# Choice of experts in three pieces, ranks four steps later, stack loads moved beside the attends

## Chip, cores and metric

The kernel runs on one core of one Trainium2 chip. The metric is the device time of one execution in microseconds (us); lower is better. The time before is 1074.1 us, the median of three runs (1072.29 to 1075.88).

## What is computed

One transformer layer over 16 sequences of 512 tokens with 128 features, float32. Cut to what matters:

```
Q      = x @ Wq.T                      # 16 heads of 8
latk   = x @ Wk_down.T                 # 64 latent features, the same for all heads
logits = (Q[h] @ q_to_latent[h]) @ latk.T / 8, causal
ctx    = softmax(logits) @ (x @ Wv_down.T)
x      = layernorm(x + concat_h(ctx @ v_up[h]) @ Wout.T)
top 2 of 8 experts by x @ w_gate, weights by softmax over the two
y      = sum over the two of weight * (silu(x @ w1[e]) * (x @ w3[e])) @ w2[e]
out    = layernorm(x + y)
```

## The kernel before, in words

The program has two stages. The **attention stage** goes through 16 batches (one sequence each), by hand-written order on each engine and with semaphores alone between the engines. A step `b` has four quads (`g` = 0 to 3, four heads each), and a quad has ten units `k` = 0 to 9. In a unit TensorE (PE) computes a block of scores for the row maxima of a later quad (`max_bank`, line 713, with its causal mask in `mask_bank`, lines 738 and 740) and a block of scores for the softmax of this quad (`score_unit`, line 688). At the units 4, 5, 7 and 9 it also multiplies the previous quad's probabilities with the values (`attend`, line 765). A place in a step is written (quad, unit) below.

- ScalarE (ACT) takes the exponential of each unit's scores (line 972). Two banks hold scores, so unit `k` of PE waits for the exponential of unit `k`-2.
- VectorE (DVE) reduces each pair of max banks to block maxima (line 1195, 1.22 us, five in a quad, `m` = 0 to 4). Two pairs of banks exist, so PE's units 2m, 2m+1 wait for the reduction two pairs earlier. In quad 2 the five reductions are the last of the next batch; `row_max` is combined behind them (lines 1347 to 1351), and the maxima of the batch after next begin at quad 3.
- POOL (GpSimd) clears the future in the probabilities (`clear_future`, line 584, five in a quad), and behind some of these it issues other work.
- SyncE (SP) has the queue of most DMAs. Its order in a step: heads of quad 2 of the batch before, six stores of the bf16 parts of q and k for batch b+2 (`store_part`, line 402), heads of quad 3, then `load_heads` (denominators and numerators, lines 424, 426), `store_recip` (line 413, and behind its landing line 416, which spreads the reciprocals over the partitions), heads of quads 0 and 1 of this batch, and six small loads of row maxima into the q stack (line 492).

Around each step other batches' work is threaded. `far` is b+2: its x is transposed and projected in quads 0 and 1, split in three bf16 parts that are stored to DRAM, and read back by ACT's queue as `q_stack` and `k_stack` (`load_stack`, line 944, two DMAs of 384 KB for each stack). The first max bank of `far`, at (3, 0) of step b, waits for all four. `prev` is b-1: its denominators are inverted by DVE (`invert_denominators`, line 1274), its heads are normalised by POOL (`normalize_heads`, line 612, behind `clear_future` (3, 1)), and PE projects them at (3, 7) (`project_out`, line 808). `done` is b-2: after its first layernorm DVE chooses two experts for each token in `choose_largest`, `choose_index`, `choose_mark` (lines 1125 to 1149), PE counts ranks (`count_ranks`, lines 791 to 797), DVE turns them into row numbers (`rank`, `place_rows`, `place_shares`, lines 1155 to 1188), and POOL scatters the tokens to DRAM with eight indirect DMAs (`scatter`, line 627).

For the first twelve batches (chunk 0), `plan` makes the list of expert jobs; SP stores eight tiles of padding behind the experts' rows (`store_padding`, line 431) once `plan(0, 0)` has given the places.

The **expert stage** then runs 144 jobs of 128 rows (two matrix products each) and ends with the sum and the second layernorm. It starts when the last batch is attended; the choice of the last two batches and their ranks are threaded into its first 37 jobs at places of their own, which the change leaves alone.

The places that the change moves are conditions in `step` of each engine, such as:

```
if (g, k) in ((1, 4), (2, 0)) and far.exists:      # ACT
    load_stack(far, g - 1)
if (g, k) == (1, 9) and done.exists:               # PE
    count_ranks(done)
```

Of the kernel before, what the change touches and what calls it, by code (L numbers as in the profile page):

```python
# [66 lines left out]
def build(nc, hidden, Wq, Wk_down, Wv_down, q_to_latent, v_up, Wout, w_gate, w1, w3, w2, out):  # L67
# [45 lines left out]
    with ctx:  # L113
# [270 lines left out]
        def _(sp):  # L384
# [65 lines left out]
            def step(b):  # L450
# [29 lines left out]
                if b.num == B - 1:  # L480
                    sp.wait_ge(s_padi, 1)
                    for x in range(X):
                        store_padding(0, x)
# [3 lines left out]
                if nxt.exists:  # L487
                    for p in range(PARTS):
                        sp.wait_ge((s_nm0, s_nm1, s_nmp)[p], nxt.num + 1)
                        for e in range(2):  # L490
                            at = HALF * e + MAX_ROW + p
                            sp.dma_start(q_stack[nxt.buf][at:at + 1].rearrange("o g (i t) -> o (g i) t", i=TT),
                                         max_parts[G * TT * e:G * TT * (e + 1), p, :]).then_inc(s_nmd[nxt.buf], 16)

# [30 lines left out]
            for u in range(RB):  # L525
                sp.wait_ge(s_o[u], 16 * len(range(u, B, RB)))

        @block.gpsimd
        def _(pool):
# [35 lines left out]
            def step(b):  # L565
                prev, far, done = b.plus(-1), b.plus(2), b.plus(-2)
# [3 lines left out]
                def clear_future(g, v):  # L570
# [15 lines left out]
                    place = TRI * g + v - (TRI * QUADS - TT * TOP)  # L586
                    if place >= 0 and done.exists:
                        scatter(done, place)
# [73 lines left out]
        def _(pe):  # L662
# [148 lines left out]
            def small(b, g, k):  # L811
# [28 lines left out]
                if (g, k) == (1, 9) and done.exists:  # L840
                    count_ranks(done)
# [91 lines left out]
        def _(act):  # L933
# [29 lines left out]
            def step(b):  # L963
                prev, nxt, far, done = b.plus(-1), b.plus(1), b.plus(2), b.plus(-2)
                for g in quads_of(b):
                    ob, og = (b, g - 2) if g >= 2 else (b.plus(-1), g + QUADS - 2)
                    for k in range(EB):
# [27 lines left out]
                        if (g, k) in ((1, 4), (2, 0)) and far.exists:  # L995
                            load_stack(far, g - 1)
# [12 lines left out]
                        if (g, k) == (1, 8) and done.exists:  # L1009
                            make_odds(done)  # L1010
# [80 lines left out]
        def _(dve):  # L1091
# [202 lines left out]
            def step(b):  # L1294
                prev, nxt, far, done = b.plus(-1), b.plus(1), b.plus(2), b.plus(-2)
                for g in quads_of(b):
                    mb, mg = (b.plus(1), g + 1) if g + 1 < QUADS else (b.plus(2), 0)
                    ob, og = (b, g - 2) if g >= 2 else (b.plus(-1), g + QUADS - 2)
                    for m in range(MB):
# [10 lines left out]
                        if (g, m) == (1, 2) and done.exists:  # L1310
                            choose_largest(done)
                            choose_index(done)
                            choose_mark(done)
                        if (g, m) == (2, 0) and done.exists:
                            rank(done)
                        if (g, m) == (2, 1) and done.exists:
                            place_rows(done)
                            place_shares(done)
                        if (g, m) == (2, 2) and prev.exists:
# [151 lines left out]
```

## Time and profile before

| | |
|---|---|
| median of three runs | 1074.1 us (1072.29 to 1075.88) |
| the profiled execution's own time | 1076.56 us |
| its span in the trace | 1074.8 us |
| PE busy / weight loads | 885.3 us (82%) / 455.5 us |
| DVE busy | 732.5 us (68%) |
| ACT busy | 614.5 us (57%) |
| POOL busy | 547.2 us (51%) |
| mean granted TensorE clock | 0.911 of full |
| attention stage, first exponential to last attend | 74.8 to 766.1 us |
| expert stage | 766.9 to 1074.8 us |

How to read it: the profile was taken of one execution, of which the runs' median is another. Busy time of an engine is an average over stages. A granted clock of 1.0 is 2.4 GHz, of 0.5 is 1.2 GHz, and a value between is the mean over a stretch that had both. "Idle before" in a timeline row is the time in which that engine had nothing before the instruction, and the name behind the arrow is what ended it. SPq and ACTq are the DMA issues on the queues of SyncE and ScalarE.

### The profile page before, as it was taken

What the parts mean: (1) busy time and instruction counts of PE and PEld (TensorE: products, weight loads), DVE (VectorE), ACT (ScalarE), POOL (GpSimd) and SP (SyncE); (2) the same over time, 40 slices, a digit from 0 to 9 for tenths busy, and PEclk for the clock granted to TensorE, in tenths of its full rate; (3) what the DMA queues carried; (4) which work ended last, traced back from release to release, by engine and by line L of the source; (5) the groups of instructions that cost most, each with busy time, mean ns of one, the idle gap of its engine ahead of it and who ended that gap; (6) DMA issues with size and microseconds to landing.
All of it is one profiled execution on the core that took longest, in us unless ns stands there. A gap on an engine that the chain in (4) does not pass through costs nothing.

```text
span 1074.8 us, 23478 instructions
## 1 busy us (share of the span) xinstructions
PE 885.3 (82%) x7527; PEld 455.5 (42%) x7527; DVE 732.5 (68%) x1788; ACT 614.5 (57%) x1371; POOL 547.2 (51%) x714
## 2 busy tenths in 40 slices
PE   3568888889898888898988988888799999999870
PEld 1233334344343443343443434432366556666540
DVE  2475768887878788868887788765365645557753
ACT  1115657566566575655765666557455545555865
POOL 3103333564646545646465465464365775557642
PEclk9857989999889899988998989888999999999985
DMA  4435259364463554635636445111322332226545
GB/s 111 100 76 128 88 117 263 111 158 128 114 142 123 132 144 118 155 106 125 150 124 137 124 115 142 58 62 57 104 82 67 85 105 83 80 73 185 159 125 156
DMA packets 123446, 126.71 MB, mean 118 GB/s; under 512 B 22940, under 2 KB 103330, under 8 KB 120256
## 3 DMA queue, kind: packets, MB, share of 16 engines
q1 hardware_dynamic: 110528, 83.11, 26.9%
q10 hardware_dynamic: 4096, 25.17, 12.3%
q0 software_dynamic: 8704, 16.93, 4.7%
q8 instruction: 65, 1.06, 0.4%
q14 instruction: 53, 0.43, 0.1%
HBM read 59.66 MB, written 65.75 MB: 117 GB/s over the span
## 4 chain that ended last, share of the span: by engine, by line
PE 50%; DVE 11%; DMA 11%; ACT 9%; POOL 8%; issue 7%; SPq 3%; ACTq 1%; DVEq 0%; POOLq 0%
PE attn L765 10%; PE maxs L888 9%; DVE part_max L1195 7%; PE maxs L713 5%; PE score L906 5%; ACT probs L972 4%; PE score L688 4%; PE misc L830 4%; POOL expert_rows L627 3%; DMA denom<-heads 3%; DMA heads<-heads_out 3%; POOL probs L584 2%; PE maxs L899 2%; PE misc L808 2%; DMA parts_k<-k_parts 2%
## 5 line engine op out<-in xcount | busy, mean ns | idle before, releaser
L972 ACT ACTIVATE probs<-score 128x512 f32<-128x512 f32 x640 | 364.3, 598 | 269.2 <-PE score L688 257.4
L1195 DVE TENSOR_REDUCE part_max<-maxs 128x8 f32<-128x1024 f32 x320 | 386.9, 1219 | 151.4 <-PE maxs L740 148.1
L584 POOL TENSOR_SCALAR_AFFINE_SELECT probs<-probs 128x512 f32<-128x512 f32 (+1 forms) x320 | 175.6, 549 | 337.1 <-ACT probs L972 335.3
L688 PE MATMUL score<-q_stack,k_stack 51*128 51x512 bf16 (+3 forms) x1024 | 255.5, 318 | 28.3 <-ACT probs L972 22.2
L713 PE MATMUL maxs<-k_stack,q_stack 48*128 48x512 bf16 (+3 forms) x1024 | 226.2, 325 | 48.1 <-DVE part_max L1195 33.8
L765 PE MATMUL attn<-probs,v_aug 128*32 128x512 f32 (+3 forms) x2048 | 215.1, 496 | 3.7 <-DVE heads_out L1304 2.1
L653 POOL DMA_INDIRECT expert_results<-q_stack,res_to x144 | 141.8, 985 | 104.6 <-issue 53.1
L713 PEld LDWEIGHTS maxs<-k_stack,q_stack 48*128 48x128 bf16 x1024 | 73.7, 98 | 213.8 <-issue 116.3
L738 PE MATMUL maxs<-ahead,rows_of 64*128 64x256 bf16 (+1 forms) x640 | 159.9, 270 | 0.0
L888 PE MATMUL maxs<-w,k_stack 128*128 x288 | 154.2, 618 | 1.1 <-ACT k_stack L1024 1.0
L627 POOL DMA_INDIRECT expert_rows<-image,row_i x128 | 126.2, 986 | 26.2 <-issue 25.0
L740 PE MATMUL maxs<-ahead,rows_of 64*128 64x128 bf16 (+1 forms) x640 | 131.5, 216 | 0.0
L688 PEld LDWEIGHTS score<-q_stack,k_stack 51*128 51x128 bf16 x1024 | 70.8, 95 | 83.4 <-ACT probs L972 73.5
L1028 ACT ACTIVATE k_stack<-maxs 128x256 f32<-128x256 f32 x144 | 55.2, 383 | 64.0 <-PE maxs L888 63.8
L906 PE MATMUL score<-w2s,k_stack 128*128 x576 | 90.6, 281 | 0.0
L1366 DVE TENSOR_TENSOR k_stack<-k_stack,maxs 128x256 f32<-128x256 f32 x144 | 60.5, 420 | 38.4 <-ACT k_stack L1028 36.9
L906 PEld LDWEIGHTS score<-w2s,k_stack 128*128 128x128 f32 x576 | 77.6, 196 | 1.4 <-issue 1.2
L1034 ACT ACTIVATE q_stack<-score,rows 128x128 f32<-128x128 f32 x144 | 52.8, 368 | 43.0 <-PE score L906 40.4
L899 PEld LDWEIGHTS maxs<-ident,k_stack 128*128 128x128 f32 x288 | 40.8, 144 | 81.8 <-issue 42.5
L740 PEld LDWEIGHTS maxs<-ahead,rows_of 64*128 64x128 bf16 x640 | 63.0, 103 | 25.1 <-issue 7.9
L1363 DVE CAST res_to<-rows 128x1 uint32<-128x1 f32 x144 | 21.8, 151 | 71.6 <-PE maxs L888 67.8
L738 PEld LDWEIGHTS maxs<-ahead,rows_of 64*128 64x128 bf16 x640 | 60.9, 100 | 6.0 <-issue 2.4
(159 smaller groups left out, 1063.8 us busy)
## 6 DMA issues: line engine op xcount, KB each, us to landing
heads<-heads_out SPq DMA_DIRECT2D x64, 256.0 KB
q_stack<-parts_q ACTq DMA_DIRECT2D x32, 384.0 KB, 5.5
k_stack<-parts_k ACTq DMA_DIRECT2D x32, 384.0 KB, 6.6
rows<-expert_rows SPq DMA_DIRECT2D x144, 65.0 KB
probs<-expert_results SPq DMA_DIRECT2D x32, 256.0 KB, 3.5
parts_q<-q_parts SPq DMA_DIRECT2D x16, 384.0 KB, 2.5
parts_k<-k_parts SPq DMA_DIRECT2D x16, 384.0 KB, 2.5
x<-_attn_hidden_states_dram SPq DMA_DIRECT2D x16, 256.0 KB, 3.1
```

Source lines behind the costliest of these rows:

```text
L584: pool.affine_select(out=blocks, in_=blocks, compare_op=ALU.is_ge, fill=0.0, base=0, pattern=pattern, channel_multiplier=-1).then_inc(s_tr ...
L627: pool.indirect_dma_start(out=xs_dram, out_offset=bass.IndirectOffsetOnAxis(ap=row_i[:, i, j:j + 1], axis=0), in_=image[:, i, j, :], in_of ...
L653: pool.indirect_dma_start(out=y_dram, out_offset=bass.IndirectOffsetOnAxis(ap=res_to[:, u:u + 1], axis=0), in_=res[:, u, :], in_offset=Non ...
L688: return pe.matmul(bank[:, c0:c0 + T - P * j], ks[lo:lo + R, HP * g + pr, P * j:P * j + P], qs[lo:lo + R, HP * g + pr, P * j:T], start=sta ...
L713: pe.matmul(bank[:, c0:c0 + P * (i + 1)], qs[lo:lo + MAX_ROW, HP * g + pr, P * i:P * i + P], ks[lo:lo + MAX_ROW, HP * g + pr, 0:P * (i + 1 ...
L738: pe.matmul(cols, rows_of[lo:lo + HALF, 0], ahead[lo:lo + HALF, 0:n], start=False, stop=True, skip_group_check=True)
L740: last = pe.matmul(cols[:, :, HALF:P], rows_of[lo:lo + HALF, 1], ahead[lo:lo + HALF, 0:n, 0:HALF], start=False, stop=True, skip_group_chec ...
L765: last = pe.matmul(attn[CT * q:CT * (q + 1), P * j:T], v_aug[:, b.buf, v0:v0 + CT], src, start=j == 0, stop=j == TT - 1)
L888: pe.matmul(psH[:, v, :], rowsT[:, n % TR, :], w13[:, bass.ds(expert[n], 1), :].rearrange("p o f -> p (o f)"), start=True, stop=True).then ...
L906: last = pe.matmul(psY[:, v, 0:E], hidT[:, v, c, :], w2_rows[:, :, c, :].rearrange("p o e -> p (o e)"), start=c == 0, stop=c == FC - 1)
L972: act.activation(probs[:, g % 2, k, :], score[:, k % 2], ACT.Exp).then_inc(s_exp, 1)
L1195: dve.tensor_reduce(part_max[:, kind, :, at:at + 4], maxs[:, (g * MB + m) % 2].rearrange("p c (i t) -> p c i t", t=P), AX.X, ALU.max)\
```

## The change

- DVE: the choice of batch `done` was one piece behind the reduction (1, m=2). Now `choose_largest` stands behind (1, 2), `choose_index` behind (1, 3) and `choose_mark` behind (1, 4).
- PE: `count_ranks` goes from (1, 9) to (2, 3), four units later. ACT's `make_odds` goes from (1, 8) to (2, 0).
- DVE: `rank` from (2, m=0) to (2, 1), `place_rows` from (2, 1) to (2, 2), `place_shares` from (2, 1) to (2, 3), and `invert_denominators` from (2, 2) to (2, 4).
- POOL: the eight scatters stood behind slots 12 to 19 of the step (a slot is 5g + v). Now six stand behind slots 14 to 19, and the last two behind slots 0 and 1 of the next step.
- ACT: the q stack is loaded behind the exponential (1, 7) instead of (1, 4), the k stack behind (1, 9) instead of (2, 0). PE attends in units 7 and 9.
- SP: the padding of chunk 0 is stored at the end of step 14 instead of in step 15.

```diff
@@ SP, step @@
-                if b.num == B - 1:
-                    sp.wait_ge(s_padi, 1)
-                    for x in range(X):
-                        store_padding(0, x)
                 if b.exists:
                     store_heads(b, 0)
                     store_heads(b, 1)
...
+                if b.num == B - 2:
+                    sp.wait_ge(s_padi, 1)
+                    for x in range(X):
+                        store_padding(0, x)
@@ POOL, step @@
+        FIRST_SCATTER = 14
-                    place = TRI * g + v - (TRI * QUADS - TT * TOP)
-                    if place >= 0 and done.exists:
-                        scatter(done, place)
+                    slot = TRI * g + v
+                    if slot >= FIRST_SCATTER and done.exists:
+                        scatter(done, slot - FIRST_SCATTER)
+                    if slot < TT * TOP - (TRI * QUADS - FIRST_SCATTER) and late.exists:
+                        scatter(late, TRI * QUADS - FIRST_SCATTER + slot)
@@ PE @@
-                if (g, k) == (1, 9) and done.exists:
+                if (g, k) == (2, 3) and done.exists:
                     count_ranks(done)
@@ ACT @@
-                        if (g, k) in ((1, 4), (2, 0)) and far.exists:
-                            load_stack(far, g - 1)
+                        if (g, k) in ((1, 7), (1, 9)) and far.exists:
+                            load_stack(far, int(k == 9))
-                        if (g, k) == (1, 8) and done.exists:
+                        if (g, k) == (2, 0) and done.exists:
                             make_odds(done)
@@ DVE @@
                         if (g, m) == (1, 2) and done.exists:
                             choose_largest(done)
+                        if (g, m) == (1, 3) and done.exists:
                             choose_index(done)
+                        if (g, m) == (1, 4) and done.exists:
                             choose_mark(done)
-                        if (g, m) == (2, 0) and done.exists:
+                        if (g, m) == (2, 1) and done.exists:
                             rank(done)
-                        if (g, m) == (2, 1) and done.exists:
+                        if (g, m) == (2, 2) and done.exists:
                             place_rows(done)
+                        if (g, m) == (2, 3) and done.exists:
                             place_shares(done)
-                        if (g, m) == (2, 2) and prev.exists:
+                        if (g, m) == (2, 4) and prev.exists:
                             invert_denominators(prev)
```

The order of DVE in quad 1 and the start of quad 2 of a middle batch, before (`part_max` is the reduction of a pair of max banks):

```order
L1128 COPY logits<-misc 128x32 [waits logits_ready]
L1131 MAX top<-logits 128x8 [waits choice_step]
L1131 MAX top<-logits 128x8 x3
L1138 TENSOR_TENSOR gap<-top 128x4 [waits choice_step]
L1140 MAX_INDEX top_at<-top,logits 128x8 x4
L1147 CAST top_f<-top_at 128x8 [waits choice_step]
L1149 TENSOR_TENSOR chosen_bf<-iota_x,top_f 128x64 [waits choice_step]
L1195 TENSOR_REDUCE part_max<-maxs 128x2x4 [waits scores_for_max_ready] x3
L1159 TENSOR_TENSOR row_of<-misc,next_row 128x32 [waits ranks_ready]
```

And now:

```order
L1132 COPY logits<-misc 128x32 [waits logits_ready]
L1135 MAX top<-logits 128x8 [waits choice_step]
L1135 MAX top<-logits 128x8 x3
L1199 TENSOR_REDUCE part_max<-maxs 128x2x4 [waits scores_for_max_ready]
L1142 TENSOR_TENSOR gap<-top 128x4 [waits choice_step]
L1144 MAX_INDEX top_at<-top,logits 128x8 x4
L1199 TENSOR_REDUCE part_max<-maxs 128x2x4 [waits scores_for_max_ready]
L1151 CAST top_f<-top_at 128x8 [waits choice_step]
L1153 TENSOR_TENSOR chosen_bf<-iota_x,top_f 128x64 [waits choice_step]
L1199 TENSOR_REDUCE part_max<-maxs 128x2x4 [waits scores_for_max_ready] x2
```

One reduction now stands between each two pieces of the choice.

The order of ACT from the q load to quad 2, before (`probs<-score` is the exponential of a unit; "x4" is four units in a row):

```order
L972 ACTIVATE probs<-score 128x512 [waits scores_ready]
L944 DMA q_stack<-parts_q 48x4096 [waits scores_ready,stacks_cleared2,q_parts_stored2]
L944 DMA q_stack<-parts_q 48x4096
L972 ACTIVATE probs<-score 128x512 [waits scores_ready] x4
L954 ACTIVATE odds<-gap 128x4 [waits gap_made]
L972 ACTIVATE probs<-score 128x512 [waits scores_ready]
L972 ACTIVATE probs<-score 128x512 [waits scores_ready,quad_attended]
L944 DMA k_stack<-parts_k 48x4096 [waits scores_ready,stacks_cleared2,k_parts_stored2]
L944 DMA k_stack<-parts_k 48x4096
L972 ACTIVATE probs<-score 128x512 [waits scores_ready]
L1002 ACTIVATE heads_out<-attn 128x512 [waits heads_stored2,quad_attended]
```

And now:

```order
L976 ACTIVATE probs<-score 128x512 [waits scores_ready] x4
L948 DMA q_stack<-parts_q 48x4096 [waits scores_ready,stacks_cleared2,q_parts_stored2]
L948 DMA q_stack<-parts_q 48x4096
L976 ACTIVATE probs<-score 128x512 [waits scores_ready] x2
L948 DMA k_stack<-parts_k 48x4096 [waits scores_ready,stacks_cleared2,k_parts_stored2]
L948 DMA k_stack<-parts_k 48x4096
L976 ACTIVATE probs<-score 128x512 [waits scores_ready,quad_attended]
L958 ACTIVATE odds<-gap 128x4 [waits gap_made]
L976 ACTIVATE probs<-score 128x512 [waits scores_ready]
```

Between the two loads stood four exponentials of quad 1, the odds and two more exponentials. Now two exponentials stand there, and the k load is ahead of quad 2's first one.

## Rows read from the trace of the kernel before

**Rows 1.** Stretches: from:to, length, busy us of PE, PEld, DVE, ACT, POOL, clock, DMA
```profile
162.90:684.20 521.30, 449.46 (x4668) 209.40 (x4665) 417.98 (x865) 325.91 (x637) 279.31 (x395) 0.93 0.52 136
378.20:421.30 43.10, 36.73 (x394) 17.14 (x390) 35.90 (x75) 27.14 (x53) 23.58 (x34) 0.96 0.50 134
421.30:466.20 44.90, 38.73 (x388) 18.15 (x389) 33.95 (x71) 27.14 (x53) 23.08 (x33) 0.89 0.50 128
509.50:550.70 41.20, 34.87 (x391) 17.02 (x389) 34.78 (x74) 27.14 (x53) 23.40 (x33) 1.00 0.53 138
766.90:1074.80 307.90, 257.46 (x1360) 170.46 (x1360) 174.41 (x669) 177.41 (x527) 181.69 (x181) 0.93 0.38 108
```

**Rows 2.** Waits of the whole run: engine, line, releaser: us, times, longest
```profile
PE misc L808 <- POOL headsT L612: 14.7, 10, 2.8
...
PE misc L791 <- DVE chosen_bf L1149: 9.4, 13, 0.7
```

**Rows 3.** Timeline of batch 7, VectorE: start, us, instruction, idle before
```profile
394.35 1.22 DVE L1195 TENSOR_REDUCE part_max<-maxs 128x8 f32<-128x1024 f32 x1 [1.38 <-PE maxs L740]
...
397.45 3.58 DVE L1195 TENSOR_REDUCE part_max<-maxs 128x8 f32<-128x1024 f32 x3
...
401.64 1.22 DVE L1195 TENSOR_REDUCE part_max<-maxs 128x8 f32<-128x1024 f32 x1 [0.31 <-PE maxs L740]
...
406.49 0.55 DVE L1274 RECIPROCAL rden<-denom 128x64 f32<-128x64 f32 x1 [0.43 <-DMA denom<-heads]
...
410.40 1.23 DVE L1195 TENSOR_REDUCE part_max<-maxs 128x8 f32<-128x1024 f32 x1
```

**Rows 4.** Timelines of ScalarE in batches 0, 1 and 7
```profile
98.48 0.60 ACT L972 ACTIVATE probs<-score 128x512 f32<-128x512 f32 x1 [2.27 <-DMA parts_k<-k_parts]
...
142.26 0.60 ACT L972 ACTIVATE probs<-score 128x512 f32<-128x512 f32 x1 [3.24 <-issue]
...
395.47 1.08 ACT L972 ACTIVATE probs<-score 128x512 f32<-128x512 f32 x2 [0.60 <-PE score L688]
...
399.69 0.78 ACTq L944 DMA_DIRECT2D k_stack<-parts_k  x2
400.52 0.60 ACT L972 ACTIVATE probs<-score 128x512 f32<-128x512 f32 x1 [0.51 <-PE score L688]
```

**Rows 5.** Timelines at the start, ScalarE's queue and PE
```profile
22.25 0.91 ACTq L944 DMA_DIRECT2D q_stack<-parts_q  x2
...
35.47 0.62 PE L713 MATMUL maxs<-k_stack,q_stack 48*128 48x512 bf16 x2 [13.33 <-DMA k_stack<-parts_k]
```

**Rows 6.** Timeline of batch 1, PE, first unit of quad 3
```profile
151.59 0.39 PE L713 MATMUL maxs<-k_stack,q_stack 48*128 48x512 bf16 x1
```

**Rows 7.** Batch 7: SyncE timeline, landing of line 416, PE timeline
```profile
408.82 0.51 SPq L416 DMA_DIRECT2D rden_all<-recip  x1
...
DMA to landing us min/median/max: 3.0/3.3/3.4
...
416.27 1.13 PE L808 MATMUL misc<-woutT,headsT 128*128 128x128 f32 x8 [1.17 <-POOL headsT L612]
```

**Rows 8.** Timelines of VectorE in batches 8 and 10
```profile
449.83 0.55 DVE L1274 RECIPROCAL rden<-denom 128x64 f32<-128x64 f32 x1 [1.11 <-DMA denom<-heads]
...
453.24 1.22 DVE L1195 TENSOR_REDUCE part_max<-maxs 128x8 f32<-128x1024 f32 x1
...
540.27 1.23 DVE L1195 TENSOR_REDUCE part_max<-maxs 128x8 f32<-128x1024 f32 x1
```

**Rows 9.** Stretches: last quad of batches 8 and 10, columns as in rows 1
```profile
453.20:466.20 13.00, 12.34 (x91) 5.38 (x89) 7.96 (x11) 4.69 (x9) 7.82 (x10) 0.61 0.35 110
540.20:550.70 10.50, 8.28 (x90) 4.17 (x88) 8.54 (x12) 4.72 (x10) 8.82 (x11) 1.00 0.37 113
```

**Rows 10.** Batch 15: timelines of POOL and of SyncE
```profile
756.51 1.27 POOL L612 TENSOR_TENSOR headsT<-numer,rden_all 128x512 f32<-128x512 f32 x1
...
748.53 8.04 SPq L431 DMA_DIRECT2D expert_rows<-padding  x8
```

More of the change, by code:

```diff
@@ L565, in step @@
             def step(b):
-                prev, far, done = b.plus(-1), b.plus(2), b.plus(-2)
+                prev, far, done, late = b.plus(-1), b.plus(2), b.plus(-2), b.plus(-3)
                 if isinstance(b.num, int) and 0 < far.num < STACK:
```

## Prediction

> **What bounds the kernel now.** I read the stretches first. The expert stage takes 307.9 us from 766.9 on, and nothing in it changes. The twelve middle batches (2 to 13) take 521.3 us, 43.4 each, at a mean clock of 0.93 [rows 1]. Batches of the same work differ: 41.2 us at clock 1.00 (batch 10), 43.1 at 0.96 (batch 7), 44.9 at 0.89 (batch 8). So what the kernel pays for a pause of PE is the pause and what a lower clock adds behind it.
>
> The waits say who holds PE up: in 13 batches the rank count waits for the last piece of the choice, 9.4 us in all (0.7 each), and in 10 batches line 808 waits for POOL's normalised heads, 14.7 us [rows 2].
>
> The timeline of VectorE in batch 7 shows why the first is not simply to be won [rows 3]. From the reduction (1, 2) at 394.35 to the first reduction of quad 3 at 410.40 DVE stands 16.05 us, with idle time of only 0.31 (before (2, 1)) and 0.43 (before the reciprocal). DVE is the bound of quad 2, and the change takes no work from it. ScalarE's timeline shows two things [rows 4]. In batch 7 the two issues of the k load take its queue for 0.78 us, and the exponential (2, 1) comes 0.51 us late. In batches 0 and 1 the k load must wait until the k parts are stored, and ACT stands still for 2.27 and 3.24 us.
>
> **The change, part by part.** Against the profiled execution's own 1076.56 us (span 1074.8, 1.8 around it), which is 2.5 above the runs' median of 1074.1.
>
> *Choice in pieces, ranks later.* The same VectorE instructions and the same rank matmuls (some 0.5 us of PE); only PE's wait of 0.7 us goes, and ACT's 0.51 with the k load's move. DVE's own chain then is the limit: 16.05 less 0.74 of idle time is 15.3 us, so it would come to quad 3 at 394.35 + 15.3 = 409.65, which is +31.4 after the batch's start at 378.2. Before, the first reduction of quad 3 stood at +32.2 in batch 7, +31.9 in batch 8 and +30.8 in batch 10 [rows 3, 8]; over batches 2 to 13 twelve such rows run from +30.7 to +33.5 with a mean of +32.2.
>
> *Stack loads closer together: the new wait.* Both loads are now issued behind exponentials (1, 7) and (1, 9), and PE needs all four DMAs at (3, 0). The one place that shows them back to back is the start: first issue 22.25, PE released at 35.47, 13.2 us later [rows 5]. In batch 7 exponential (1, 7) is the second of the pair at 395.47, so it starts at about 395.96, and an issue follows some 0.3 behind its exponential (the one ahead of the k load began at 400.52 less 0.51 less its own 0.60, 399.41, and the issue at 399.69 [rows 4]): 396.2. Plus 13.2 gives 409.4; plus some 0.6 for two units of PE, the reduction starts at 410.0, +31.8. That is later than DVE's +31.4, so it decides. A wait of PE at (3, 0) of some 3 us for the stacks takes the place of those removed. Queued behind it are the scores (3, 0), ACT's exponentials and POOL's clearing, whose next users in quad 3 all wait for the reduction as well. Bounds: +31.4 (loads in time), +32.8 (loads 1 us slower than at the start, when heads and numerators share the queues). I take +31.8: 0.4 under the mean, **-4.8 us** over 12 batches (bounds -9.6 and +7.2).
>
> The Trainium skill, DMA: Bandwidth & Descriptors, section Queues, rings and completion order, says that each DMA engine takes turns between the queues' rows. By that rule the last k part, on SP's row, would not stand behind the whole q load on ACT's, so that the wait in batches 0 and 1 had another cause and would stay (rival 3). ACT's late exponentials in these two batches speak against it, though no row here shows the queues apart.
>
> *Batches 0 and 1.* The k part's store now meets no q load. Of the 2.27 + 3.24 us of ACT [rows 4] all or nothing may be won, as quad 3 then waits for the stacks instead. In batch 1 the exponential (2, 0) ended at 139.0 (142.26 less 3.24); (1, 7) began 3 to 4 us ahead of that (4.05 in batch 7, with the rank wait in it), so the loads issued behind it would end, 13.5 later, at 148.5 to 149.5, where quad 3 began at 151.59 [rows 6]: 2 to 3 us of the 3.24 are won. I take **-3.5 us** (bounds -5.5 and 0).
>
> *Clock.* The last quad, from its first reduction to the next batch, took 13.0 us at clock 0.61 (batch 8) and 10.5 at 1.00 (batch 10) [rows 9], 10.9 in batch 7, and 11.2 in the mean (43.4 less 32.2). Now PE has done quad 2 early and stands idle for some 3 us ahead of quad 3 in every batch, where before the gaps were spread. Such a pause went ahead of the lower level in batch 8: 1.11 us of DVE waiting for denominators [rows 8] held PE up, and quad 3 ran mostly at 1.2 GHz. I expect a fall in each batch, but earlier, partly while PE waits anyway: 11.5 us in place of 11.2, **+3.6 us** (bounds 10.5: -8.4; 13.0: +21.6).
>
> *Reciprocal two reductions later.* DVE no longer stands for the denominators (1.11 us in batch 8, 0.43 in batch 7). But the chain behind it starts later. From the reciprocal at 406.49 to line 416 at 408.82 and its landing 3.3 later are 5.6 us [rows 3, 7]. In the change the reciprocal comes directly before the row maxima, about 1.3 ahead of +31.4: at +30.1, landed at +35.7. POOL finished its product just before PE's line 808 at 416.27, so began it at 414.9, +36.7 [rows 7]. It is hidden with 1.0 to spare; every us beyond that is paid in each batch. SP's stores of the heads of quads 0 and 1 stand behind the wait for it and are used a batch later: 0.
>
> *Scatters.* Two of five leave POOL's queue ahead of the heads' product and go to slots 0 and 1 of the next step, where POOL waits for exponentials. In the middle batches the stack wait comes first, 0. In batch 15 no stack is loaded and POOL's product comes at 756.51 [rows 10], straight behind a scatter; two scatters are some 2 us. I take **-2 us** for batches 14 and 15 (bounds -2.5 and 0).
>
> *Padding.* Its 8.0 us of SP's queue [rows 10] go from ahead of the last batch's heads to the end of step 14, where the next store delayed is that of heads (14, 2), needed later. The expert stage begins with the last attend, not with SP: 0. If that cover were gone, some us of rows' loads.
>
> Sum: -4.8 - 3.5 + 3.6 - 2 = -6.7, so 1069.9 for the profiled execution and **1067** for the median. About 0.3% (3.2 us) is what a measurement of this kernel can tell from no change.
>
> **The rivals.**
> 1. *Stacks in time, clock kept.* If the loads land before DVE needs them and the last quad takes 10.5 to 11 us: -9.6 - 5 - 4 - 2, about 1054. For it: batch 10 shows such a pass. Against it: the 13.2 us at the start.
> 2. *Slower: the pause drops the clock through the whole last quad.* Place: (3, 0), PE waiting for the k stack. Each batch then takes 31.8 + 13.0 = 44.8 in place of 43.4: +16.8, less 3.5 and 2: +11, 1085. It decides for a slower kernel from a last quad of 12.1 us on (31.8 + 12.1 = 43.9, +6 against the 5.5 won elsewhere). For it: batch 8's row. Against it: when the pause is early, attends at the lower level fill PE and the clock came back within quad 3 in batches such as 7. The Trainium skill, TensorE: Matmul & The Clock Gate, section HAM oscillation, states the rule against this change: a PE that waits for a load in each pass starts each burst slow; batch 8's row agrees with it, batch 7's clock of 0.96 less so.
> 3. *No gain at the start.* The k parts land as late as before, for a cause other than the q load: term -3.5 falls away, and the stacks come as at the start: about 1071.
> 4. *The change does not do what it says.* The third piece of the choice, now behind reduction (1, 4), is later than the rank count at (2, 3), and the same 0.7 us stand there: with the stack wait, about 1074.
>
> **How the numbers follow.** The forecast has 0.50, own range 1060 to 1073; rival 1 0.16; rival 2 0.18; rival 3 0.10; rival 4 0.06. Faster by over 0.3% (under 1070.9): 0.45 of the forecast, all of rival 1, 0.03 of rival 3: 0.64. Slower (over 1077.3): rival 2, 0.18. Within: 0.05 + 0.07 + 0.06 = 0.18. The range 1053 to 1085 takes in rivals 1 and 3 and rival 2's price, with the tails beyond left out.
>
> **What would show it.** Right: line 791's wait for `chosen_bf` gone; no wait of ACT before (2, 1) in batches 0 and 1; DVE's reciprocal never waiting for denominators; a new wait of PE for `k_stack` by DMA of 2 to 4 us in each batch, 30 to 45 us in all; the first reduction of quad 3 at +31.4 to +32.3; a clock that falls near quad 3 in nearly every batch. Wrong: that new wait absent or under 10 us in all (rival 1), last quads of 12 us and more with clock under 0.7 (rival 2), line 808 waiting longer for `headsT` than before because line 416 lands late, or PE held at (2, 3) by the choice (rival 4).

## The result, and the profile after

The changed kernel takes **1092.7 us** in the median of four runs (1084.45 to 1095.13), beside 1073.6 for the kernel before: ratio 1.016, interval 1.010 to 1.022. It is slower; 1067 and faster was forecast, and the range ended at 1085. The profiled execution took 1095.13 us with a span of 1093.4, which is 18.6 more than the span before.

First the stretches (from:to, length, busy us of PE, PEld, DVE, ACT, POOL, then clock, DMA share and GB/s): batches 2 to 13, last quad of batches 6 and 7, batches 14 and 15 to the last attend, and the rest.

```profile
159.89:692.68 532.79, 464.43 (x4667) 212.88 (x4665) 410.54 (x865) 324.73 (x637) 276.27 (x392) 0.88 0.51 133
370.45:382.43 11.98, 10.85 (x89) 4.71 (x88) 7.89 (x11) 4.56 (x9) 7.88 (x10) 0.72 0.36 116
415.01:428.27 13.26, 12.16 (x85) 5.29 (x85) 8.26 (x13) 4.15 (x10) 7.50 (x10) 0.61 0.36 108
692.68:781.80 89.12, 77.96 (x593) 27.06 (x592) 45.74 (x138) 50.35 (x97) 46.02 (x67) 0.73 0.22 68
781.80:1093.40 311.60, 257.42 (x1360) 169.43 (x1360) 175.96 (x670) 176.93 (x527) 181.24 (x181) 0.93 0.38 106
```

The twelve middle batches went from 521.3 to 532.8 us, 43.44 to 44.40 each, their clock from 0.93 to 0.88 [rows 1]. Batches 0 and 1 won 3.2 us (88.1 to 84.9, up to 159.89). Batches 14 and 15 lost 7.2 (81.9 before, at clock 0.87), and the expert part 2.9 (308.7 before). With 0.2 at the start that is the 18.6.

The waits of the whole run (us, times, longest) show what was removed and what came instead.

```profile
PE maxs L717 <- DMA k_stack<-parts_k: 39.8, 14, 13.2
...
POOL headsT L616 <- DMA rden_all<-recip: 11.5, 7, 2.0
...
PE misc L812 <- POOL headsT L616: 4.3, 3, 1.7
PE misc L795 <- DVE chosen_bf L1153: 3.3, 13, 0.5
```

PE waits for the k stack (39.8 us, 13.2 of it at the start as in [rows 5]). Its wait for the choice fell from 9.4 to 3.3 and that for the heads from 14.7 to 4.3 [rows 2]. These gains did not become time. The VectorE timeline of batch 7 (start, us, instruction, idle before) shows a part of the reason. It answers to [rows 3].

```profile
403.86 2.44 DVE L1199 TENSOR_REDUCE part_max<-maxs 128x8 f32<-128x1024 f32 x2
406.21 0.18 DVE L1163 TENSOR_TENSOR row_of<-misc,next_row 128x32 f32<-128x32 f32 x1
...
408.20 1.23 DVE L1199 TENSOR_REDUCE part_max<-maxs 128x8 f32<-128x1024 f32 x1 [1.61 <-PE maxs L744]
...
410.13 1.23 DVE L1199 TENSOR_REDUCE part_max<-maxs 128x8 f32<-128x1024 f32 x1 [0.25 <-PE maxs L744]
411.27 0.26 DVE L1182 TENSOR_SCALAR odds<-odds 128x4 f32<-128x4 f32 x1
...
412.27 0.55 DVE L1192 CAST row_i<-row_f 128x8 uint32<-128x8 f32 x1
412.73 1.21 DVE L1199 TENSOR_REDUCE part_max<-maxs 128x8 f32<-128x1024 f32 x1
413.86 0.54 DVE L1278 RECIPROCAL rden<-denom 128x64 f32<-128x64 f32 x1
...
415.01 1.23 DVE L1199 TENSOR_REDUCE part_max<-maxs 128x8 f32<-128x1024 f32 x1
```

After the ranks DVE has nothing to do and stands 1.61 us for PE, which is busy for 3.07 of the 3.13 us from (2, 1) to (2, 2), at a clock of 0.58:

```profile
405.07:408.20 3.13, 3.07 (x20) 0.80 (x24) 1.49 (x4) 1.20 (x3) 0.64 (x1) 0.58 0.94 147
```

In that stretch the kernel before had rows and shares (lines 1168 to 1188). Now the shares (lines 1182 to 1192, 411.27 to 412.73) stand between reductions (2, 3) and (2, 4), where DVE is the one that others wait for. From (1, 2), at 398.56, to quad 3 are 16.45 us, where 15.3 were forecast; 1.86 of it is idle time.

By place, the 11.5 us that the middle batches lost stand in the last quad: it takes 12.15 us in the mean where it took 11.23, at a clock of 0.69 for 0.87, while the first reduction of quad 3 comes as late as before. PE's busy time in these batches rose from 449.5 [rows 1] to 464.4 us with the same instructions.

One part of the change did what it was to do. DMA issues with KB each and median us to landing:

```profile
k_stack<-parts_k ACTq DMA_DIRECT2D x32, 384.0 KB, 10.4
...
parts_k<-k_parts SPq DMA_DIRECT2D x16, 128.0 KB, 1.7
...
denom<-heads SPq DMA_DIRECT2D x16, 32.0 KB, 2.4
```

And in the kernel before:

```profile
parts_k<-k_parts SPq DMA_DIRECT2D x16, 128.0 KB, 6.3
...
denom<-heads SPq DMA_DIRECT2D x16, 32.0 KB, 5.9
```

With the q load three units later the k parts' last piece lands 1.7 us after its issue (6.3 in the kernel before) and the denominators in 2.4 (5.9 before). ACT's two waits in batches 0 and 1 [rows 4] are gone.

### The profile page after: what moved, and what is told of

It is laid out like the page before. It is cut to its first block, busy times and chain, and to the rows that moved or that the text cites. A ratio compares the mean times of both kernels' runs of the same rounds, so it can differ in the third digit from the quotient of the medians.

```text
span 1093.4 us, 23478 instructions
## 1 busy us (share of the span) xinstructions
PE 910.8 (83%) x7527; PEld 459.2 (42%) x7527; DVE 725.4 (66%) x1788; ACT 612.6 (56%) x1371; POOL 545.3 (50%) x714
## 4 chain that ended last, share of the span: by engine, by line
PE 57%; DVE 13%; DMA 11%; ACT 7%; issue 6%; SPq 4%; POOL 1%; ACTq 0%; DVEq 0%; POOLq 0%
PE attn L769 14%; PE maxs L892 9%; DVE part_max L1199 9%; DMA k_stack<-parts_k 7%; PE maxs L717 7%; PE score L692 5%; PE score L910 5%; PE misc L834 4%; ACT probs L976 3%; PE maxs L903 2%; PE misc L812 2%; PE maxs L742 2%; PE misc L838 2%; PE misc L787 1%; PE attn L886 1%
## 5 line engine op out<-in xcount | busy, mean ns | idle before, releaser
L717 PE MATMUL maxs<-k_stack,q_stack 48*128 48x512 bf16 (+3 forms) x1024 | 230.5, 332 | 66.5 <-DMA k_stack<-parts_k 39.8
L692 PE MATMUL score<-q_stack,k_stack 51*128 51x512 bf16 (+3 forms) x1024 | 262.9, 327 | 17.2 <-ACT probs L976 11.0
L769 PE MATMUL attn<-probs,v_aug 128*32 128x512 f32 (+3 forms) x2048 | 232.8, 533 | 2.0 <-POOL probs L586 1.8
L742 PE MATMUL maxs<-ahead,rows_of 64*128 64x256 bf16 (+1 forms) x640 | 162.4, 275 | 0.0
L744 PE MATMUL maxs<-ahead,rows_of 64*128 64x128 bf16 (+1 forms) x640 | 134.0, 221 | 0.0
L744 PEld LDWEIGHTS maxs<-ahead,rows_of 64*128 64x128 bf16 x640 | 64.5, 106 | 28.7 <-issue 13.4
L903 PEld LDWEIGHTS maxs<-ident,k_stack 128*128 128x128 f32 x288 | 40.2, 143 | 83.8 <-DVE k_stack L1373 41.7
L742 PEld LDWEIGHTS maxs<-ahead,rows_of 64*128 64x128 bf16 x640 | 61.8, 101 | 8.5 <-issue 3.8
## 6 DMA issues: line engine op xcount, KB each, us to landing
k_stack<-parts_k ACTq DMA_DIRECT2D x32, 384.0 KB, 10.4
```

Source lines behind the costliest of these rows:

```text
L692: return pe.matmul(bank[:, c0:c0 + T - P * j], ks[lo:lo + R, HP * g + pr, P * j:P * j + P], qs[lo:lo + R, HP * g + pr, P * j:T], start=sta ...
L717: pe.matmul(bank[:, c0:c0 + P * (i + 1)], qs[lo:lo + MAX_ROW, HP * g + pr, P * i:P * i + P], ks[lo:lo + MAX_ROW, HP * g + pr, 0:P * (i + 1 ...
L742: pe.matmul(cols, rows_of[lo:lo + HALF, 0], ahead[lo:lo + HALF, 0:n], start=False, stop=True, skip_group_check=True)
L744: last = pe.matmul(cols[:, :, HALF:P], rows_of[lo:lo + HALF, 1], ahead[lo:lo + HALF, 0:n, 0:HALF], start=False, stop=True, skip_group_chec ...
L769: last = pe.matmul(attn[CT * q:CT * (q + 1), P * j:T], v_aug[:, b.buf, v0:v0 + CT], src, start=j == 0, stop=j == TT - 1)
```

## The experiments

Theories at the start: **S**, the late stacks at (3, 0) and the lower clock behind that wait; **R**, the reciprocal moved; **C**, the choice, ranks and shares moved. Each kernel is compared with the kernel before on the same chip, by ratio and 95% interval. Single executions of one kernel spread over some 1 to 2%, so ratios carry the verdicts, and a profile only says where.

### First round: which part

Changed kernel, loads put back:

```diff
-if (g, k) in ((1, 7), (1, 9)) and far.exists:
-    load_stack(far, int(k == 9))
+if (g, k) in ((1, 4), (2, 0)) and far.exists:
+    load_stack(far, g - 1)
```

> The changed kernel with only the two stack loads put back behind exponentials (1, 4) and (2, 0). Theory S (the stacks): the loss of 19 us over the kernel before comes from PE waiting at (3, 0) for the stacks and from the half clock behind that pause. Then this one loses the wait of line 717 for k_stack (40 us there) down to the 13 us at the start, its middle batches return to 43.4 us or less, and it stands at 1062 to 1074 us. Its batches 0 and 1 lose their gain (about 3 us) if it came from the loads. Theory R (the reciprocal): the loss comes from the denominators' inverse landing late for POOL's heads (11.5 us of wait in the changed kernel) and line 808 behind it. Then this kernel stays at 1083 us or more. Theory C (the choice): placing the shares one reduction later holds DVE up in quad 2; it also stays above 1080 us.

Measured 1.0227 (1.014 to 1.031): PE's stack wait is down to 14.3 us, 13.1 of it at the start, and the loss stays. The opposite edit, in the kernel before:

> The kernel before with only the two stack loads moved to (1, 7) and (1, 9). Theory S: middle batches of about 44.4 us as in the changed kernel, a wait of line 717 for k_stack of 30 us or more, 1080 to 1090 us in all. Theories R and C: the loads alone cost little, 1068 to 1077 us.

Measured **0.998** (0.994 to 1.002). Its profile has the wait in full and no loss. The wait, and batches 2 to 13 with columns as above:

```profile
PE maxs L713 <- DMA k_stack<-parts_k: 41.4, 14, 13.2
```

```profile
158.25:681.48 523.23, 455.99 (x4667) 211.01 (x4665) 409.43 (x865) 325.22 (x636) 278.85 (x394) 0.91 0.53 136
```

43.6 us a batch with 41.4 us of waiting for the stack. S falls: the loads are not the cause by themselves, and the pause at (3, 0) alone costs nothing that these runs can tell. The reciprocal alone:

```diff
-if (g, m) == (2, 2) and prev.exists:
+if (g, m) == (2, 4) and prev.exists:
     invert_denominators(prev)
```

> The kernel before with only the inverse of the denominators moved from behind reduction (2, 2) to behind (2, 4). Theory S: the inverse lands before POOL needs it when quad 3 is not late, so within 3 us of the kernel before. Theory R: a wait of POOL for rden_all of 10 us or more, line 808 later by as much, 1080 us or more. Theory C: no change.

Measured 1.0017 (0.997 to 1.006): R falls. Then the changed kernel with loads, reciprocal and padding as before:

```diff
-if (g, k) in ((1, 7), (1, 9)) and far.exists:
-    load_stack(far, int(k == 9))
+if (g, k) in ((1, 4), (2, 0)) and far.exists:
+    load_stack(far, g - 1)
...
-if (g, m) == (2, 4) and prev.exists:
+if (g, m) == (2, 2) and prev.exists:
     invert_denominators(prev)
...
-if b.num == B - 2:
+if b.num == B - 1:
     sp.wait_ge(s_padi, 1)
```

> The kernel before with the choice in three pieces and the ranks, odds, rows and shares later, and the scatters moved with them; loads, reciprocal and padding as before. Theory S: PE's wait for the choice is gone (6 to 9 us of waits, of which DVE's bound in quad 2 takes most), 1068 to 1076 us. Theory R: the same. Theory C: 1080 us or more, from DVE reaching quad 3 later.

Measured 1.013 (1.004 to 1.022), 44.9 us a batch. C stands.

### Second and third round: which piece of it

The last kernel with the choice in one piece again:

```diff
 if (g, m) == (1, 2) and done.exists:
     choose_largest(done)
-if (g, m) == (1, 3) and done.exists:
     choose_index(done)
-if (g, m) == (1, 4) and done.exists:
     choose_mark(done)
```

> The kernel before with the ranks, odds, rank, rows, shares and scatters at the changed kernel's places, and the choice in one piece behind (1, 2) as before. Theory C1 (covered work uncovered): before, rows and shares (1.9 us of VectorE) stood in the stretch from reduction (2, 1) to (2, 2), which lasts 3 us anyway because TensorE is late there; in the changed kernel the shares (1.2 us) stand in the stretch (2, 3) to (2, 4), which goes from 1.2 to 2.5 us, while the first stays near 3. Then this kernel has the stretch of quad 2 at 11.5 to 12.3 us in place of 10.6 and 1.0 to 1.8% more time than before, as with the choice moved too. Theory C2 (the choice in pieces): the loss comes from the pieces between (1, 2) and (2, 0), and this kernel is within 0.4% of the kernel before.

Measured 1.017 (1.010 to 1.025). The choice's pieces are not it. Then the kernel of the first round's last experiment, and the changed kernel, each with this edit:

```diff
 if (g, m) == (2, 1) and done.exists:
     rank(done)
-if (g, m) == (2, 2) and done.exists:
     place_rows(done)
-if (g, m) == (2, 3) and done.exists:
     place_shares(done)
```

> The previous round's kernel with choice, ranks and scatters moved (1.3% slower than before), with VectorE's rows and shares directly behind the ranks, all three behind reduction (2, 1). Theory C1: the shares are under TensorE's slow stretch again; quad 2 takes 10.4 to 11 us in place of 12.2, and the kernel is within 0.4% of the kernel before. Theory C2, and a third, C3 (TensorE's rank matmuls in quad 2, where it is late already): nothing is won, still 1.0% or more over the kernel before.

> The changed kernel with only VectorE's rows and shares directly behind the ranks at (2, 1). Theory C1: at most 0.5% over the kernel before, as the wait for the k stack at (3, 0) then sets quad 3 and batches 0 and 1 keep their gain. Theories C2 and C3: no change against the changed kernel's 1.6%.

Measured **0.9946** (0.990 to 0.999) and **0.9959** (0.992 to 1.000). The whole loss is in where rows and shares stand; the rank matmuls in quad 2 cost nothing. Batch 7 of the changed kernel with this one edit (VectorE's timeline, then PE's wait of the whole run):

```profile
401.30 0.18 DVE L1163 TENSOR_TENSOR row_of<-misc,next_row 128x32 f32<-128x32 f32 x1
...
402.05 0.16 DVE L1182 TENSOR_SCALAR odds<-odds 128x4 f32<-128x4 f32 x1
...
403.25 3.48 DVE L1199 TENSOR_REDUCE part_max<-maxs 128x8 f32<-128x1024 f32 x3
406.65 0.54 DVE L1278 RECIPROCAL rden<-denom 128x64 f32<-128x64 f32 x1
...
408.12 1.22 DVE L1199 TENSOR_REDUCE part_max<-maxs 128x8 f32<-128x1024 f32 x1 [0.56 <-PE maxs L744]
```

```profile
PE maxs L717 <- DMA k_stack<-parts_k: 38.3, 15, 13.2
```

(2, 1) stood at 400.15 and (2, 2) at 403.25: 3.10 us with the shares in between, where the changed kernel took 3.13 (405.07 to 408.20) without them. But the clock differs, 1.00 here for 0.58 there:

```profile
400.15:403.25 3.10, 3.04 (x33) 1.16 (x35) 2.89 (x13) 1.66 (x4) 1.04 (x2) 1.00 1.01 175
```

So this pair does not show the shares covered by PE; the stretches by clock, below the table, do that. Quad 3 begins at +30.6.

The shares alone, in the kernel before (scatters from slot 14, so that they don't come ahead of their rows):

```diff
 if (g, m) == (2, 1) and done.exists:
     place_rows(done)
+if (g, m) == (2, 3) and done.exists:
     place_shares(done)
```

> The kernel before with one piece of VectorE's work moved: the shares from behind reduction (2, 1) to behind (2, 3) (with the scatters from POOL's slot 14, so that they don't come before their rows). Theory C1: the stretch (2, 1) to (2, 2) stays near 3 us, (2, 3) to (2, 4) goes from 1.2 to 2.4, so 1.0 to 1.8% slower than the kernel before. Theory C3 (the rank matmuls in quad 2): no change, within 0.4%. If the next kernel of this round is as slow, it was the scatters.

Measured **1.0115** (1.006 to 1.017). The control, scatters and padding in the kernel before:

```diff
-if b.num == B - 1:
+if b.num == B - 2:
     sp.wait_ge(s_padi, 1)
...
+if slot >= FIRST_SCATTER and done.exists:
+    scatter(done, slot - FIRST_SCATTER)
```

> The kernel before with only the padding stored one batch sooner and the scatters from POOL's slot 14, two of eight in the next batch. By the forecast: 2 us won in batches 14 and 15, nothing elsewhere, so 0.998 of the kernel before. If the scatters are what cost the changed kernel time: 1.01 or more.

Measured 0.9947 (0.991 to 0.998): together they are worth about half a per cent; they were not run apart. So one move of 1.2 us of VectorE's work by two reductions costs about 1% (0.6 to 1.7). Batch 5 of the kernel with the shares alone moved shows the same picture:

```profile
321.23 1.22 DVE L1199 TENSOR_REDUCE part_max<-maxs 128x8 f32<-128x1024 f32 x1 [1.03 <-PE maxs L744]
...
323.56 1.22 DVE L1199 TENSOR_REDUCE part_max<-maxs 128x8 f32<-128x1024 f32 x1 [0.64 <-PE maxs L744]
324.70 0.26 DVE L1182 TENSOR_SCALAR odds<-odds 128x4 f32<-128x4 f32 x1
...
326.15 1.21 DVE L1199 TENSOR_REDUCE part_max<-maxs 128x8 f32<-128x1024 f32 x1
```

Other places for them. In the kernel before behind (3, 1), with scatters from slot 16:

```diff
+if (g, m) == (3, 1) and done.exists:
     place_shares(done)
```

> The kernel before with only the shares moved from behind (2, 1) to behind (3, 1), and the scatters from POOL's slot 16 on. Theory C1: VectorE has 2.8 us of idle time per batch in quad 3, but the 1.25 us leave a stretch of quad 2 that TensorE holds at 2.9 us, so 0 to 0.5 us are won in quad 2, 0 to 0.5 lost in quad 3: within 0.4% of the kernel before. If VectorE's work were the bound of all of quad 2, 1.25 us per batch would be won, 15 us in all (1.4% faster).

Measured 1.013 (1.005 to 1.021). The expectation missed. As it said, quad 2 won nothing (10.95 us a batch beside 10.59 before). But quad 3 took 12.3 beside 11.2, though VectorE has idle time there, and line 812's wait for the heads grew to 17.0 us over 12 waits (14.7 over 10 before). What made it longer stays open. And the changed kernel with the shares one reduction sooner:

```diff
-if (g, m) == (2, 3) and done.exists:
     place_shares(done)
```

> The changed kernel with only the shares one reduction sooner, behind (2, 2) with the rows. Theory C1 (covered only in the stretch (2, 1) to (2, 2), which TensorE holds at 3 us): the 1.2 us go from (2, 3) to (2, 4) over to (2, 2) to (2, 3), which goes from 1.7 to 2.9; still 1.2 to 1.8% slower than the kernel before. Rival (it is the place just ahead of the reciprocal and the row maxima that costs, since three pieces of work stand in a row there): within 0.5% of the kernel before.

Measured 1.0041 (1.001 to 1.008): worse than at (2, 1) (0.996), but by 0.8%, not by the 1.2 or more expected; better than at (2, 3) (1.016). That lies in the rival's range, within 0.5%: theory C1 missed here, and that the place just ahead of the reciprocal and the row maxima costs more than the others is not ruled out. All stretches together, in us, means over batches 2 to 13, each worked out from its twelve rows of the reduction in VectorE's timeline:

| from reduction to reduction | before | changed | shares at (2, 1) | shares at (2, 2) | before, shares alone at (2, 3) |
|---|---|---|---|---|---|
| (2, 0) to (2, 1) | 1.81 | 1.36 | 1.30 | 1.36 | 1.87 |
| (2, 1) to (2, 2) | 3.15 | 2.61 | 3.07 | 2.36 | 3.17 |
| (2, 2) to (2, 3) | 2.46 | 1.70 | 1.39 | 3.03 | 2.26 |
| (2, 3) to (2, 4) | 1.21 | 2.56 | 1.21 | 1.18 | 2.47 |
| (2, 4) to (3, 0) | 1.96 | 2.46 | 2.95 | 2.56 | 1.94 |
| quad 3 to next batch | 11.23 | 12.15 | 11.33 | 11.84 | 11.16 |

The row of the shares' new place grows by their full 1.3 us or more. The row they left gives back 0.5 to 0.7 in the changed kernel and nothing in the kernel before. These are means over two kinds of batches, which the clock of the stretch (2, 1) to (2, 2) parts:

| (2, 1) to (2, 2): batches, mean us | clock 1.00 | clock 0.5 to 0.75 |
|---|---|---|
| before | 6 of 2.95 | 6 of 3.36 |
| before, shares alone at (2, 3) | 3 of 2.34 | 9 of 3.45 |
| shares at (2, 1) | 6 of 3.10 | 6 of 3.04 |
| changed | 4 of 1.97 | 8 of 2.93 |

At full clock VectorE is the bound with the shares in the stretch (these rows have no wait for PE), and moving them out gives 0.6 us back, or 1.1 with the rows. At the lower clock it gives 0.1 or nothing: there PE is late, and the shares lie beside its work. And with the shares gone the lower clock came in more of the batches, nine for six and eight for six. So the cover is real, but only in a part of the batches. Whether the move itself lowers the clock there is not shown.

From the changed kernel to the one with the shares at (2, 1) the time up to quad 3 falls by 0.8 us a batch and the last quad by another 0.8. With the shares alone moved in the kernel before, the last quad stays (11.16), and with the loads alone it grows little (11.46); the changed kernel has both and takes 12.15, and 11.74 with the loads put back. So no single part is shown to make the last quad longer. With the shares at (2, 1) the last two rows tell the stacks' share: 2.95 us up to quad 3, where PE waits for the k stack.

### The loads again

The q load back at (1, 4), the k load left at (1, 9): in the kernel with the shares at (2, 1), and in the changed kernel.

```diff
-if (g, k) in ((1, 7), (1, 9)) and far.exists:
+if (g, k) in ((1, 4), (1, 9)) and far.exists:
     load_stack(far, int(k == 9))
```

> The changed kernel with the rows and shares behind the ranks at (2, 1), and the q stack's load back behind exponential (1, 4); the k stack's stays behind (1, 9). Theory C1 with the stacks' price: the wait of line 717 for k_stack at (3, 0) falls from 2 us per batch to under 0.5, quad 3 from 11.3 to 10.8 us, the middle batches to 42.2 or less, 1060 to 1070 us, 0.985 to 0.993 of the kernel before. If the wait at (3, 0) costs nothing (VectorE would be late there anyway): as the kernel without the q load's move, 0.996.

> The changed kernel with only the q stack's load back behind exponential (1, 4). Theory C1: the shares still uncover, and the wait for the stacks is gone: 1.01 to 1.02 of the kernel before, so no better than the changed kernel by more than 0.5%. Theory S (the stacks' late landing at (3, 0), by now against the evidence of the loads' own run): the loss is gone, within 0.4% of the kernel before.

Measured 1.0108 (1.004 to 1.018) and 1.032 (1.024 to 1.040): 1.5% worse than their twins, against every expectation. The wait for the stack did go, but another came. The first of the two (a wait of the whole run, then the issues):

```profile
ACT probs L976 <- DMA parts_k<-k_parts: 25.2, 10, 3.4
```

```profile
parts_k<-k_parts SPq DMA_DIRECT2D x16, 128.0 KB, 6.6
```

The k load waits for the k parts, whose last piece takes 6.6 us to land when the q load was issued ahead of it. It holds ScalarE's queue meanwhile, and the exponentials behind it: the batch 0 and 1 wait of [rows 4], now in most batches. A test with the k load alone at its old place (both loads as in the kernel before, shares at (2, 1)):

```diff
-if (g, k) in ((1, 4), (1, 9)) and far.exists:
-    load_stack(far, int(k == 9))
+if (g, k) in ((1, 4), (2, 0)) and far.exists:
+    load_stack(far, g - 1)
```

> The changed kernel with rows and shares directly behind the ranks at (2, 1), and both stack loads at the places of the kernel before: (1, 4) and (2, 0). It differs from the run with the q load at (1, 4) and the k load at (1, 9), 1.011, in the k load's place alone. Theory K (the k load's issue blocks ScalarE until the k parts' store has landed, and the q load at (1, 4) is ahead of that store in the transfers): ScalarE's wait of 22 us for parts_k at (2, 0) is gone in the middle batches, and the kernel stands at 0.992 to 1.000. Rival (an early q load takes something else, such as bandwidth of other transfers): still 1.007 or more.

Measured 1.002 (0.999 to 1.006). The expectation missed, in the time by a little and in the wait: in ten of the twelve middle batches the k load is still issued only when the last k part lands (some 0.02 us behind it), and the odds behind it start 1.2 to 2.6 us late. The profile puts most of these waits down to other releasers. Over the middle batches ScalarE stood 19.3 us behind the k load, for 28.1 in the run before this one. 0.9% came back, though the two intervals overlap. The firm pair is 1.011 beside 0.996, which differ in the q load's place alone: its later place is what makes the k load's earlier one free. This kernel differs from the one at 0.9946 only in the reciprocal and the padding, and is 0.7% slower; so the reciprocal at (2, 4) may cost something when the loads are early. That was not run apart.

Last, that control kernel (padding and scatters) with the loads moved too:

```diff
-if (g, k) in ((1, 4), (2, 0)) and far.exists:
-    load_stack(far, g - 1)
+if (g, k) in ((1, 7), (1, 9)) and far.exists:
+    load_stack(far, int(k == 9))
```

> The kernel before with the rest of the change: both stack loads at (1, 7) and (1, 9), the padding sooner, the scatters from slot 14; choice, ranks, rows, shares and reciprocal as before. If the parts add up (loads 0.998, padding and scatters 0.995): 0.990 to 0.998 of the kernel before. If the loads' wait at (3, 0) costs something once the rest is right: 1.00.

Measured 0.9961 (0.992 to 1.001). The four versions at 0.995 to 0.996 can't be told from each other by their intervals. The best of them is half a per cent faster than the kernel before.

## Why the prediction was wrong, point by point

- **The step that failed** is the first term: "The same VectorE instructions", so that DVE's chain "is 15.3 us", -4.8. The sum took work on the bounding engine as worth the same wherever it stands. But DVE was not the bound in each stretch of quad 2: from (2, 1) to (2, 2) the work fitted beside PE's in the batches in which PE ran at the lower clock. Moved out of there, it leaves idle time behind (the waits for PE in quad 2 went from 9.7 to 15.8 us in twelve batches, 13.1 of them before (2, 2) for 2.9, where none was forecast; the 5.4 us before the reciprocal did go) and is paid in full at (2, 3). The first reduction of quad 3 came at +32.25 in the mean, where +31.8 was forecast and +32.2 stood before: +0.5 for -4.8. With the shares at (2, 1) it came at +31.4, the forecast's bound. What showed this already: in batch 7 of the kernel before, the reduction at the end of the stretch with rows and shares waited for PE, which the prediction's reading of the idle time left out:

```profile
404.84 1.23 DVE L1195 TENSOR_REDUCE part_max<-maxs 128x8 f32<-128x1024 f32 x1 [0.16 <-PE maxs L740]
```

- **Clock**, the larger miss. 12.15 us for the last quad, for 11.5: +11.0 in place of +3.6. With the pause but the shares at (2, 1) it is 11.33 (11.46 with the loads alone), so the term was near for the pause. The extra 0.8 us go with the shares, but only in this company: moved alone they leave the last quad at 11.16. Their way there was not tested separately; the clock in quad 3 is lower (0.69 as a mean of the twelve stretches, beside 0.80), and what lowers it stays open.
- **The sum.** From -6.7 forecast to +18.6 in the profile are 25.3 us: 5.3 in the first term, 7.4 in the clock's, 9.2 in batches 14 and 15, 2.9 in the expert part, 0.5 at the start and in batches 0 and 1. The experiments bear on the first two.
- **Rival 2** had the sign, the place and near enough the size: last quads of 12 us and more (12.15 in the mean) at a clock under 0.7 (0.69) were its sign, and they came. Its cause does not suffice and is not needed. It put the loss on the pause at (3, 0); the run with the loads alone has this pause and no loss, and the changed kernel with the loads put back has the loss (1.0227) and no pause. The Trainium skill, TensorE: Matmul & The Clock Gate, section HAM oscillation, says that a PE waiting for a load in each pass starts each burst slow. The run with the loads alone agrees in part: clock 0.91 beside 0.93, with 0.2 us a batch more in the last quad.
- **The stacks' wait** was right: 2 us a batch, 26.6 us beside the start (30 to 45 in all was forecast, 39.8 came). Most of it lay beside VectorE's later chain: DVE itself waited before its first reduction of quad 3 in five of the twelve batches only, 4.1 us in all, beside 10.8 us in ten with the shares at (2, 1).
- **Batches 0 and 1**: -3.2 us for -3.5, and by the mechanism forecast, ACT's two waits gone. That the size fits so well is partly luck: over the kernels profiled these two batches took 83.8 to 87.8 us with both loads moved (five kernels) and 86.5 to 89.7 with both in their old places (ten), some 2 us apart in the mean. Rival 3 falls, and with it the reading of the rule it rested on (the Trainium skill, DMA: Bandwidth & Descriptors, section Queues, rings and completion order: each DMA engine takes turns between the queues' rows). Turns or not, a piece of 128 KB took 6.3 us to land with the q load ahead on another queue and 1.7 without it (5.4 to 6.7 and 1.7 to 1.8 over all kernels).
- **Reciprocal**: nothing by itself, right for its own run (1.0017, 0.997 to 1.006). In the changed kernel it comes at +30.9 for +30.1, because of the shares; POOL then waits 11.5 us for it, 1.8 with the shares at (2, 1). PE's wait for the heads is shorter than before all the same.
- **Scatters and padding**: -2 forecast; alone the two gave -0.5%, 5.7 us of that chip's median of 1079.5 (in its profile 1.9 us in batches 14 and 15, and 3.4 in the middle batches, where none was forecast). In the changed kernel's profile batches 14 and 15 lost 7.2 us, with the same PE instructions (x593) 10.8 us longer busy and a clock of 0.73. Over the kernels profiled here these two batches took 77 to 89 us, and no part of the change sorts them. What made them slow in this execution stays open, and so do the 2.9 us of the expert part.
- **Rival 4** (PE held by the choice) came in small: 0.3 us a batch at line 795.

## What to carry to other kernels

An instruction of an engine costs nothing only in a stretch that another engine fills, and which engine fills it can change with the clock from batch to batch; before moving work by a place or two, measure the length of each stretch and what its end waits for, and cost the move by the stretch it leaves and the one it enters. A new wait in a profile is not a loss by itself: run that part alone, and beside the other parts too, as two moves can cost together what neither costs alone. And where an issue has to wait for a transfer, the engine's whole queue stands behind it, so look at what was issued ahead of the transfer waited for.

## What the runs showed of the hardware

- A small store on one queue is slowed by a large load issued ahead of it on another: 128 KB landed in 1.7 to 1.8 us with no such load ahead and in 5.4 to 6.7 with two loads of 384 KB ahead (medians of each kernel); 32 KB of denominators, on the same queue as that store, in 2.3 to 2.7 and 5.6 to 6.7.
- The same two loads, issued close together behind (1, 7) and (1, 9), land the k stack a median of 8.3 to 10.4 us after its issue, 6.2 to 6.8 when the k load stands apart at (2, 0).
- The granted clock in a stretch isn't set by a wait of some 2 us alone: quad 3 had one ahead of it at a mean clock of 0.69 in one kernel and 0.80 in its twin, which differ in the place of 1.2 us of VectorE's work.
